# A gated cross-attention and expert layer on eight cores: context and key weights loaded in halves, keys computed by batch pairs, value placements in multiples of 16 rows, new orders on all engines

## The chip, the cores and the metric

One Trainium2 chip, all 8 cores, float32. Each core works on 4 of the 32 batches and has its own copy of the weights; the cores exchange nothing. The time is that of the slowest core, in device microseconds.

## The reference, cut to what matters

```python
# x: (32, 256, 256); ctx_512: (32, 77, 128); 16 heads of width 16
q, k, v = ln(x) @ Wq + bq, ctx @ Wk + bk, ctx @ Wv + bv
attn = softmax(q k^T / 4)                          # per head, over 77 keys
x = x + tanh(g_xattn) * ((attn v) @ Wo + bo)
h = ln(x)
coef = top2_of_8(softmax(h @ router))              # others 0, not renormalised
routed = sum_e coef[e] * (silu(h @ gate[e]) * (h @ up[e])) @ down[e]
shared = (silu(h @ shared_gate) * (h @ shared_up)) @ shared_down
x = x + tanh(g_ffn) * (routed + shared)
```

## The kernel before, in words

Every engine has its own list of steps written out by hand; one call such as `scores(0, 3)` is batch 0, step 3. Steps of different engines are tied by semaphores alone. So the order in each list decides what stands in front of what, and a step that waits holds back all behind it on its engine.

**Loads (SyncE, SP below).** SP issues all transfers: rows of batch 0, the constants (the identity for transposes, the biases), the context `cT` of all four batches (77 rows each, side by side: 308 columns), the key weights `wk` (4 groups of 128 columns), value, query weights, the output bias, rows of batch 1, the output weights, the router, and the first three of six pieces of expert weights. Then come the placements (L235 to L246, `spread_values`), the rows of batches 2 and 3, and the last three pieces.

**Start (TensorE, PE below).** `keep_warm(62)` runs 62 matmuls on zeros. `keys(g)` (L340) is one matmul for head group g and all four batches; the halves of the result go through ScalarE (`keys_hi`, L539) and VectorE (`keys_lo`, L719). `turn_x` transposes the normed rows, `queries(b)` projects them, `values(h)` (L348) computes the values of two batches, which ScalarE copies to `vn` (`values_out`). `bias_through_wo` (L302) multiplies the value bias by the output weights, into a bank of `ps_gu`.

**Placements.** The value rows of the 8 heads of a half stand one head after the other in 616 rows, in 5 blocks of 128 partitions (`vbd`), each head in its own columns and the rest zero. A head of 77 rows is copied there by one or two transfers from SBUF to SBUF, 12 in all, of 77, 51, 26, 77, 25, 52, 76, 1, 77, 50, 27 and 77 rows of 136 numbers. `attend(b, t)` waits for all twelve.

**Attention.** For each batch 8 steps `scores(b, s)` (4 head groups times two row halves), a maximum on VectorE (`maxima`), 4 exponentials on ScalarE (ACT below; `exps`, L585), transposes (`turn_p`), copies (`probs_out`), `attend`, `normalise`, `turn_o`, `out_proj`, `residual`. GpSimd (POOL) spreads the keys (`keys_spread`) before the scores of a batch.

**Experts.** `turn_x2`, `x2_hi`, `x2_lo` give the rows for `gate_up(b, m)` (12 matmuls, L466) and `down(b, m)` (6 matmuls, L490), 10 chunks for each batch. `route(b)` gives the coefficients. The weights are split in a high part on ScalarE (`weights_hi(n)`, L648) and a low part on VectorE (piece 0) or POOL (`weights_lo(1)` to `(5)`). Steps of the experts of one batch stand between steps of the attention of the next.

Of the kernel before, what the change touches and what calls it, by code (L numbers as in the profile page):

```python
# [74 lines left out]
def build(nc, x, ctx_in, consts_in, bo_in, wq_in, wk_in, wv_in, wo_in, wr_in, wg_in, wu_in, wd_in, out):  # L75
    with ExitStack() as ctx:
# [220 lines left out]
        def _(pe):  # L297
# [42 lines left out]
            def keys(g):  # L340

                pe.wait_ge(l_c, 16)
                pe.wait_ge(l_wk, 16)
# [159 lines left out]
            scores(1, 5); turn_p(1, 0, 1); turn_p(1, 0, 2); attend(1, 0); turn_x2(0); scores(1, 6); scores(1, 7)
            turn_p(1, 1, 0); gate_up(0, 0); gate_up(0, 1); turn_p(1, 1, 1); turn_p(1, 1, 2); route(0)
            gate_up(0, 2); attend(1, 1); turn_coefs(0); down(0, 0); turn_x(2); gate_up(0, 3); queries(2)
            turn_o(1); gate_up(0, 4); scores(2, 0); scores(2, 1); out_proj(1); scores(2, 2); down(0, 1)
            gate_up(0, 5); scores(2, 3); scores(2, 4); turn_p(2, 0, 0); gate_up(0, 6); down(0, 2); turn_p(2, 0, 1)
            scores(2, 5); turn_p(2, 0, 2); down(0, 3); gate_up(0, 7); down(0, 4); turn_x2(1); gate_up(0, 8)
            gate_up(0, 9); route(1); scores(2, 6); down(0, 5); scores(2, 7); down(0, 6); attend(2, 0)
            turn_coefs(1); down(0, 7); turn_p(2, 1, 0); turn_x(3); gate_up(1, 0); queries(3); turn_p(2, 1, 1)  # L510
            down(0, 8); turn_p(2, 1, 2); gate_up(1, 1); scores(3, 0); scores(3, 1); down(0, 9); gate_up(1, 2)
            scores(3, 2); gate_up(1, 3); attend(2, 1); gate_up(1, 4); turn_o(2); down(1, 0); gate_up(1, 5)
# [535 lines left out]
```

## Time and profile before

| | |
|---|---|
| runs | 176.34 us median of 3 (176.03 to 178.63) |
| profiled execution | 176.66 us; its slowest core is core 4 |
| span of that core | 174.6 us, which leaves 2.06 us around it |
| spans of the other cores | 171.9 to 173.1 us |
| PE busy | 162.4 us (93%) |
| ACT, POOL, VectorE (DVE) busy | 100.0, 110.9, 96.6 us |
| transfers | 12.11 MB, mean 69 GB/s |

The span runs from a core's first to its last instruction, and all positions below are microseconds from its start. PE's busy share counts pipelined matmuls from start to end; where it stands idle is told by the waits. A row of a timeline reads: start, length, engine, line, operation, what it writes and reads, how many, and in brackets the idle time before it and what ended that.

### The profile page before, as it was taken

Reading aid. Unit: us, or ns where it says so; the run is one execution under the profiler, and the core shown is the slowest. Engines: PE = TensorE matmul, PEld = TensorE weight load, DVE = VectorE, ACT = ScalarE, POOL = GpSimd, SP = SyncE. Lnnn points to the kernel's source line nnn. Section 1 sums busy time; section 2 is a strip of 40 time slices with the busy share of each in tenths; the row PEclk is TensorE's granted clock in tenths of the full one; section 3 lists DMA queues with packets and bytes.
Section 4 is the critical chain, followed back from the end, with each engine's and each line's share of the span. In section 5 each row is a group of like instructions: output and inputs, shape, how many; then the busy total and the mean of one; then the engine's idle time right before and its main releaser. Section 6 shows DMA issues by size and latency. Waiting matters only on the chain.

```text
span 174.6 us, 3733 instructions; the slowest of 8 cores (171.9 to 174.6 us)
## 1 busy us (share of the span) xinstructions
PE 162.4 (93%) x1258; PEld 153.8 (88%) x1258; DVE 96.6 (55%) x298; ACT 100.0 (57%) x298; POOL 110.9 (64%) x142
## 2 busy tenths in 40 slices
PE   7598788777999999999999999999999999999993
PEld 7566577666898999999999999999999999999993
DVE  0126856958559288359467537356646462354342
ACT  2235999998936398685575665844417525333440
POOL 8527354999995267897860984443617857688550
PEclk9969999999999999999999999999999999999999
DMA  5997116900000520000330100000061000610001
GB/s 101 193 303 279 42 30 150 405 20 4 0 0 0 169 79 0 6 2 0 118 128 17 43 0 4 2 0 4 2 242 48 16 0 2 244 57 7 0 0 60
DMA packets 6109, 12.11 MB, mean 69 GB/s; under 512 B 709, under 2 KB 3916, under 8 KB 5580
## 3 DMA queue, kind: packets, MB, share of 16 engines
q1 hardware_dynamic: 6092, 11.89, 21.4%
q8 instruction: 10, 0.16, 0.4%
q14 instruction: 7, 0.06, 0.1%
HBM read 10.47 MB, written 1.08 MB: 66 GB/s over the span
## 4 chain that ended last, share of the span: by engine, by line
PE 74%; DVE 7%; DMA 6%; SPq 6%; issue 2%; ACT 2%; DVEq 0%
PE ps_gu L466 32%; PE ps_d L490 14%; PE ps_c L397 7%; SPq L244 5%; PE ps_c L416 4%; DMA wk<-in_wk 4%; PE ps_s L365 3%; DMA x<-in_x 3%; PE ps_a L336 2%; PE ps_s L490 2%; PE ps_b L384 2%; PE ps_s L344 1%; PE ps_c L384 1%; PE ps_a L428 1%; PE ps_a L320 1%
## 5 line engine op out<-in xcount | busy, mean ns | idle before, releaser
L972 POOL TENSOR_TENSOR h<-hf,h 128x256 fp32r<-128x256 f32 x38 | 27.8, 737 | 15.4 <-ACT h L638 15.2
L466 PE MATMUL ps_gu<-x2T,wg 128*128 128x256 f32 x240 | 36.5, 287 | 0.3 <-issue 0.3
L466 PE MATMUL ps_gu<-x2T,wu 128*128 128x256 f32 x240 | 35.3, 282 | 0.0
L585 ACT ACTIVATE pr<-ps_s,mx 128x77 f32<-128x77 f32 x128 | 30.8, 337 | 7.7 <-DVE mx L737 7.4
L466 PEld LDWEIGHTS ps_gu<-x2T,wg 128*128 128x128 f32 x240 | 31.4, 188 | 0.6 <-issue 0.5
L466 PEld LDWEIGHTS ps_gu<-x2T,wu 128*128 128x128 f32 x240 | 31.6, 188 | 0.0
L490 PE MATMUL ps_d<-wd,h 128*128 128x256 f32 x210 | 31.4, 286 | 0.0
L967 POOL TENSOR_TENSOR hf<-hf,ffn_whole 128x256 f32<-128x256 f32 x32 | 23.4, 736 | 8.6 <-DVE hf L838 7.2
L623 ACT ACTIVATE ffn_whole<-ps_gu 128x256 f32<-128x256 f32 x31 | 11.9, 384 | 29.4 <-PE ps_gu L466 29.3
L490 PEld LDWEIGHTS ps_d<-wd,h 128*128 128x128 f32 x210 | 27.5, 189 | 0.1
L950 POOL TENSOR_TENSOR kbd<-kt,consts 128x616 fp32r<-128x616 f32 x16 | 19.4, 1217 | 11.2 <-DVE kt L721 7.1
L830 DVE SCALAR_TENSOR_TENSOR ffn_whole<-ffn_whole,ps_gu 128x256 f32<-128x256 f32 x31 | 13.0, 418 | 21.1 <-ACT ffn_whole L623 21.0
L838 DVE TENSOR_TENSOR hf<-ps_gu,ffn_whole 128x256 f32<-128x256 f32 x40 | 16.8, 422 | 11.5 <-POOL ffn_whole L959 9.8
L397 PE MATMUL ps_c<-vbd,pT 128*128 128x136 f32 (+1 forms) x160 | 20.1, 279 | 1.4 <-DVE pT L747 1.4
L397 PEld LDWEIGHTS ps_c<-vbd,pT 128*128 128x128 f32 (+1 forms) x160 | 19.2, 188 | 1.9 <-DVE pT L747 1.9
L737 DVE TENSOR_REDUCE mx<-ps_s 128x4 f32<-128x308 f32 x32 | 15.0, 472 | 7.4 <-PE ps_s L365 6.9
L638 ACT CAST h<-hf 128x256 fp32r<-128x256 f32 x40 | 16.1, 406 | 4.7 <-PE ps_s L490 2.4
L365 PE MATMUL ps_s<-kbd,qs 128*128 128x308 f32 x64 | 15.4, 335 | 1.9 <-ACT pr L585 1.3
L959 POOL TENSOR_TENSOR ffn_whole<-ffn_whole 128x256 f32<-128x256 f32 x9 | 6.6, 731 | 12.8 <-ACT ffn_whole L628 12.6
L365 PEld LDWEIGHTS ps_s<-kbd,qs 128*128 128x128 f32 x64 | 9.8, 189 | 4.3 <-DVE qs L730 3.3
L730 DVE SCALAR_TENSOR_TENSOR qs<-ps_a,consts,qs 64x256 fp32r<-64x256 f32 x16 | 7.7, 483 | 6.0 <-ACT qs L575 5.5
L575 ACT ACTIVATE qs<-ps_a,consts 64x256 fp32r<-64x256 f32 x16 | 7.5, 468 | 3.6 <-PE ps_a L336 3.3
(110 smaller groups left out, 243.6 us busy)
## 6 DMA issues: line engine op xcount, KB each, us to landing
ffn_whole<-coef_scratch SPq DMA_DIRECT2D x4, 1024.0 KB, 5.0
ffn_whole<-in_wg SPq DMA_DIRECT2D x2, 640.0 KB, 8.0
ffn_whole<-in_wu SPq DMA_DIRECT2D x2, 640.0 KB, 9.2
ffn_whole<-in_wd SPq DMA_DIRECT2D x2, 640.0 KB, 10.3
x<-in_x SPq DMA_DIRECT2D x4, 256.0 KB, 5.2
out<-x SPq DMA_DIRECT2D x3, 256.0 KB, 2.2
wk<-in_wk SPq DMA_DIRECT2D x1, 256.0 KB, 6.3
wq<-in_wq SPq DMA_DIRECT2D x1, 256.0 KB, 6.1
```

Of the source, the lines that this page charges most:

```text
L365: last = mm(ps_s[:, s % 2, 0:HALF], qs[:, g, t * P:(t + 1) * P], kbd[:, n, g], start=(n == 0), stop=(n == 1))
L397: last = mm(ps_c[:, m * VW:(m + 1) * VW], pT[0:rows, t, at], vbd[0:rows, i, :, m, b], start=(i == 0), stop=(i == NB - 1))
L466: last = mm(ps_gu[:, n_ch % 2, at:at + S], w2[:, w, k, c * P:(c + 1) * P], x2T[:, b % 2, a, k], start=(n == 0), stop=(n == 3 * KD - 1))
L490: last = mm(d_cols(b, t), h2[:, n_ch % HBUF, a, t * P:(t + 1) * P], wd[:, w, column_of(b, m)], start=(m == 0 and n == 0 and (t == 0 or b = ...
L585: last = nc.scalar.activation(pr[:, t, m, at:at + LK], ps_s[:, s % 2, j * LK:(j + 1) * LK], ACT.Exp, bias=mx[:, s, j:j + 1])
L638: nc.scalar.copy(h2[:, n_ch % HBUF, 0], hf[:, n_ch % HBUF]).then_inc(f_hhi, 1)
L737: V.tensor_reduce(mx[:, s], ps_s[:, s % 2, 0:HALF].rearrange("p (j k) -> p j k", j=HPS), AX.X, ALU.max, negate=True).then_inc(a_mx, 1)
L830: V.scalar_tensor_tensor(sg[:, c], th[:, c], 1.0, ps_gu[:, c, 0:S], ALU.add, ALU.mult).then_inc(f_sg_dve, 1)
L838: V.tensor_tensor(hf[:, n_ch % HBUF], ps_gu[:, c, S:2 * S], sg[:, c], ALU.mult).then_inc(f_h, 1)
L950: G.tensor_tensor(kbd[:, :, g].rearrange("p n (j k) -> p n j k", j=HG), kt[:, b, :, g].unsqueeze(2).broadcast_to([P, 2, HG, LK]), key_mask ...
L967: G.tensor_tensor(v, v, coef_rows[b % 2][:, column_of(b, m) - NSH], ALU.mult).then_inc(f_hc, 1)
L972: G.tensor_tensor(h2[:, n_ch % HBUF, 1], hf[:, n_ch % HBUF], f32(h2[:, n_ch % HBUF, 0]), ALU.subtract).then_inc(f_hlo, 1)
```

## The change

1. **Context.** It is loaded in two halves of two batches each, `cT[:, h]`. Each batch has 112 columns: 16 of zeros, its 77, and 19 of zeros.
2. **Key weights.** They are loaded in two halves, two head groups each.
3. **Load order.** Rows of batch 0, context half 0, key weights half 0, constants, key weights half 1, query weights, value weights, rows of batch 1, output bias, context half 1, output weights, router, expert pieces.
4. **Keys by batch pairs.** `keys(h, g)` is a matmul of 154 columns, eight in all. The four of the first pair stand at the start, the four of the second between steps of batches 0 and 1. `keys_hi` and `keys_lo` follow them, also eight each. All but the first two results use the two banks of `ps_gu`.
5. **Values.** They are computed for 112 rows, so each head's 77 rows lie between zero rows, and the column of ones (which gives the sum of a softmax) is copied from a column of the constants that is 1 in the 77 rows and 0 elsewhere. `values` stands behind `queries(0)`.
6. **Placements.** The twelve transfers copy 80, 64, 32, 80, 32, 64, 80, 16, 80, 64, 32 and 80 rows; what they copy beyond a head's rows is zeros.
7. **Value bias.** `bias_through_wo` writes to `ps_d`; `down(0, 0)` waits for its reader instead of `gate_up(0, 0)`.
8. **Orders.** New orders on PE, ACT, DVE and POOL.

```diff
-        cT = sb("cT", [P, B, LK])
+        cT = sb("cT", [P, 2, HB, CROW])
-        vn = sb("vn", [LK, HPM, KD, B, VC])
+        vn = sb("vn", [CROW, HPM, KD, B, VC])
...
+        def key_cols(n):
+            return (ps_gu if n > 1 else ps_s)[:, n % 2, 0:HB * LK]
...
+            def load_context(h):
+                sp.dma_start(cT[:, h].rearrange("p b k -> p (b k)"), ctx_in[h]).then_inc(l_c[h], 16)
+
+            def load_keys(n):
+                own = slice(n * QG // 2, (n + 1) * QG // 2)
+                sp.dma_start(wk[:, own], wk_in[:, own]).then_inc(l_wk[n], 16)
...
-                        sp.dma_start(vbd[r - i * P:e - i * P, i, j].rearrange("p m b c -> p (m b c)"),
-                                     vn[r - j * LK:e - j * LK, j].rearrange("p m b c -> p (m b c)")).then_inc(l_v, 16)
+                        at, rows = r - i * P, -(-(e - r) // 16) * 16
+                        at = min(at, P - rows)
+                        k = i * P + at - j * LK + LEAD
+                        sp.dma_start(vbd[at:at + rows, i, j].rearrange("p m b c -> p (m b c)"),
+                                     vn[k:k + rows, j].rearrange("p m b c -> p (m b c)")).then_inc(l_v, 16)
...
             load_batch(0)
+            load_context(0)
+            load_keys(0)
             sp.dma_start(consts[:], consts_in).then_inc(l_consts, 16)
-            sp.dma_start(cT[:].rearrange("p b k -> p (b k)"), ctx_in).then_inc(l_c, 16)
-            sp.dma_start(wk[:].rearrange("p g c -> p (g c)"), wk_in).then_inc(l_wk, 16)
+            load_keys(1)
+            sp.dma_start(wq[:], wq_in).then_inc(l_wq, 16)
             sp.dma_start(wv[:], wv_in).then_inc(l_wv, 16)
-            sp.dma_start(wq[:], wq_in).then_inc(l_wq, 16)
+            load_batch(1)
             sp.dma_start(bo_gained[:], bo_in).then_inc(l_bo, 16)
-            load_batch(1)
+            load_context(1)
             sp.dma_start(wo[:], wo_in).then_inc(l_wo, 16)
...
-                pe.wait_ge(a_klo, 3)
                 for m in range(KD):
-                    last = mm(ps_gu[:, 0, 0:D], bv_rows[:, m], wo[:, m], start=(m == 0), stop=(m == KD - 1))
+                    last = mm(ps_d[:, 0:D], bv_rows[:, m], wo[:, m], start=(m == 0), stop=(m == KD - 1))
...
+            def keys(h, g):
+
+                n = QG * h + g
+                pe.wait_ge(l_c[h], 16)
+                pe.wait_ge(l_wk[g // 2], 16)
+                if h:
+                    pe.wait_ge(a_klo, n - 1)
+                mm(key_cols(n), wk[:, g], cT[:, h, :, LEAD:LEAD + LK], start=True, stop=True).then_inc(a_k, 1)
...
-                    last = mm(bank[0:LK, (b % 2) * D:(b % 2 + 1) * D], cT[:, b], wv[:], start=True, stop=True)
+                for n in range(HB):
+                    last = mm(bank[0:CROW, n * D:(n + 1) * D], cT[:, h, n], wv[:], start=True, stop=True)
...
-                        pe.wait_ge(w_bsum, 1)
+                        pe.wait_ge(a_klo, 2 * QG)
...
-                if m == 0 and b > 0:
-                    pe.wait_ge(f_acc, TPB * b)
+                if m == 0:
+                    pe.wait_ge(*((f_acc, TPB * b) if b > 0 else (w_bsum, 1)))
...
-            keep_warm(62); keys(0); keys(1); keys(2); turn_x(0); values(0); values(1); queries(0); keys(3)
...
+            keep_warm(62); keys(0, 0); keys(0, 1); keys(0, 2); turn_x(0); keys(0, 3); queries(0); values(0)
+            values(1); scores(0, 0); scores(0, 1); bias_through_wo(); scores(0, 2); turn_p(0, 0, 0); scores(0, 3)
...
+                dve.wait_ge(l_consts, 16)
+                V.tensor_copy(vn[:, :, :, :, DK:VC].rearrange("k j m b c -> k (j m b c)"),
+                              consts[0:CROW, CS_ROW:CS_ROW + 1].broadcast_to([CROW, HPM * KD * B])).then_inc(w_vones, 1)
...
+                    pool.wait_ge(a_klo, QG * (b // HB) + g + 1)
```

**SP's first loads**, from the first transfer on. Before:

```order
L232 DMA x<-in_x 128x2x256
L249 DMA consts<-in_consts 128x150
L250 DMA cT<-in_ctx 128x308
L251 DMA wk<-in_wk 128x512
L252 DMA wv<-in_wv 128x256
L253 DMA wq<-in_wq 128x512
L254 DMA bo_gained<-in_bo 128x256
```

Changed:

```order
L243 DMA x<-in_x 128x2x256
L246 DMA cT<-in_ctx 128x224
L250 DMA wk<-in_wk 128x256
L272 DMA consts<-in_consts 128x151
L250 DMA wk<-in_wk 128x256
L274 DMA wq<-in_wq 128x512
L275 DMA wv<-in_wv 128x256
L243 DMA x<-in_x 128x2x256
L277 DMA bo_gained<-in_bo 128x256
L246 DMA cT<-in_ctx 128x224
L279 DMA wo<-in_wo 128x512
```

The first keys need the second and third transfer now, where they needed the third and fourth. The second context half is the tenth.

**PE from the first keys to the first scores** (`cT,wk` keys, `consts,xh` turn_x, `wv,cT` values, `xT,wq` queries, `kbd,qs` scores). Before:

```order
L344 MATMUL ps_s<-cT,wk 128x308 x2
L344 MATMUL ps_gu<-cT,wk 128x308
L320 MATMUL ps_a<-consts,xh 128x128 x4
L354 MATMUL ps_b<-wv,cT 77x256 x2
L354 MATMUL ps_c<-wv,cT 77x256 x2
L336 MATMUL ps_a<-xT,wq 128x256 x4
L365 MATMUL ps_s<-kbd,qs 128x308 x4
```

Changed:

```order
L369 MATMUL ps_s<-cT,wk 128x154 x2
L369 MATMUL ps_gu<-cT,wk 128x154
L342 MATMUL ps_a<-consts,xh 128x128 x4
L369 MATMUL ps_gu<-cT,wk 128x154
L358 MATMUL ps_a<-xT,wq 128x256 x4
L378 MATMUL ps_b<-wv,cT 112x256 x2
L378 MATMUL ps_c<-wv,cT 112x256 x2
L389 MATMUL ps_s<-kbd,qs 128x308 x4
```

The queries moved ahead of the values, which now stand right before the first scores.

**ACT up to the rows for the experts of batch 0** (`pr` exponentials, `xh` the norm of a batch, `oT` attended_out, `wg`, `wu` weight pieces, `pT` probs_out, `kt` keys, `x2h` and `x2T` the second norm and x2_hi of batch 0). Before:

```order
L551 ACTIVATE xh<-x,shift,rstd 128x256 x2
L600 COPY oT<-ps_b 128x512
L585 ACTIVATE pr<-ps_s,mx 128x77 x8
L648 CAST wg<-ffn_whole 128x2x640
L594 COPY pT<-ps_b 128x512
L648 CAST wu<-ffn_whole 128x2x640
L585 ACTIVATE pr<-ps_s,mx 128x77 x4
L560 ACTIVATE x2h<-x,shift,rstd 128x256 x2
L585 ACTIVATE pr<-ps_s,mx 128x77 x4
L606 CAST x2T<-ps_a 128x512
```

Changed:

```order
L625 COPY oT<-ps_b 128x512
L610 ACTIVATE pr<-ps_s,mx 128x77 x8
L619 COPY pT<-ps_b 128x512
L567 ACTIVATE kt<-ps_gu,consts 128x2x77 x2
L673 CAST wg<-ffn_whole 128x2x640
L610 ACTIVATE pr<-ps_s,mx 128x77 x4
L585 ACTIVATE x2h<-x,shift,rstd 128x256 x2
L610 ACTIVATE pr<-ps_s,mx 128x77 x4
L631 CAST x2T<-ps_a 128x512
L673 CAST wu<-ffn_whole 128x2x640
```

The norm of batch 2 and weight piece 4 moved behind `x2T`; keys of the second pair came in front of it.

## Rows read from the trace of the kernel before

**Rows 1.** Spans and granted clock of all cores: the two slowest

```profile
core 3: 173.1 us, clock 1.000
core 4: 174.6 us, clock 0.990
```

**Rows 2.** Core 4 by stretches: busy time, instructions, last three columns PEclk, DMA share, GB/s

```profile
8.66:18.77 10.11, 9.50 (x36) 6.76 (x36) 5.24 (x16) 5.32 (x13) 4.79 (x7) 0.83 0.79 257
18.77:47.09 28.32, 22.85 (x152) 19.06 (x151) 20.02 (x51) 26.68 (x81) 21.91 (x19) 1.00 0.30 99
56.81:171.40 114.59, 114.58 (x930) 113.14 (x931) 61.99 (x192) 60.47 (x189) 70.64 (x101) 1.00 0.13 45
```

**Rows 3.** Core 3 by stretches, same columns (PE, PEld, DVE, ACT, POOL busy)

```profile
8.37:16.80 8.43, 7.83 (x36) 5.80 (x36) 5.42 (x16) 5.32 (x12) 4.79 (x7) 1.00 0.95 306
16.80:45.10 28.30, 22.97 (x152) 19.05 (x150) 20.41 (x51) 26.68 (x80) 21.86 (x19) 1.00 0.36 104
```

**Rows 4.** Timeline of core 3, 8 to 17 us: keys to the first exponentials

```profile
8.37 1.27 PE L344 MATMUL ps_s<-cT,wk 128*128 128x308 f32 x4 [1.43 <-DMA wk<-in_wk]
10.00 0.60 PE L320 MATMUL ps_a<-consts,xh 128*128 128x128 f32 x4
10.64 0.69 DVE L717 COPY xT<-ps_a 128x512 f32<-128x512 f32 x1 [0.18 <-PE ps_a L320]
11.50 0.60 ACT L536 COPY vn<-ps_b 77x512 f32<-77x512 f32 x1 [0.78 <-PE ps_b L354]
12.17 1.89 PE L336 MATMUL ps_a<-xT,wq 128*128 128x256 f32 x8
14.09 0.47 ACT L575 ACTIVATE qs<-ps_a,consts 64x256 fp32r<-64x256 f32 x1 [1.14 <-PE ps_a L336]
15.18 0.20 ACT L652 CAST wr<-wr_whole 128x16 fp32r<-128x16 f32 x1
15.41 0.52 ACT L542 ACTIVATE kt<-ps_gu,consts 128x308 fp32r<-128x308 f32 x1
16.80 1.84 ACT L585 ACTIVATE pr<-ps_s,mx 128x77 f32<-128x77 f32 x8
```

**Rows 5.** DMA issues of core 3: count, KB each, us from issue to landing

```profile
wq<-in_wq SPq DMA_DIRECT2D x1, 256.0 KB, 6.8
cT<-in_ctx SPq DMA_DIRECT2D x1, 154.0 KB, 5.4
```

**Rows 6.** Timeline of core 3, SP: issues by start and length

```profile
1.73 0.43 SPq L250 DMA_DIRECT2D cT<-in_ctx  x1
3.15 0.43 SPq L253 DMA_DIRECT2D wq<-in_wq  x1
12.98 9.55 SPq L244 DMA_DIRECT2D vbd<-vn  x12
22.57 1.07 SPq L232 DMA_DIRECT2D x<-in_x  x2
```

**Rows 7.** Chain of waits of core 4: the first and the eighth placement, start and length

```profile
14.95 0.95 SPq L244
20.63 0.64 SPq L244
```

**Rows 8.** Timeline of core 3, PE: the first attend

```profile
24.69 0.51 PE L397 MATMUL ps_c<-vbd,pT 128*128 128x136 f32 x3
```

**Rows 9.** Groups by line on ACT, core 4, 18.7 to 46.3 us: busy, mean ns, idle before

```profile
L585 ACT ACTIVATE pr<-ps_s,mx 128x77 f32<-128x77 f32 x56 | 13.3, 350 | 1.4 <-DVE mx L737 1.3
L648 ACT CAST wu<-ffn_whole 128x1280 fp32r<-128x1280 f32 x2 | 2.6, 1276 | 0.0
L551 ACT ACTIVATE xh<-x,shift,rstd 128x256 f32<-128x256 f32 x4 | 2.2, 629 | 0.0
```

**Rows 10.** Timeline of core 4, 33 to 47 us, POOL: low parts of the weights

```profile
33.43 4.20 POOL L977 TENSOR_TENSOR wu<-ffn_whole,wu 128x1280 fp32r<-128x1280 f32 x1
44.32 2.91 POOL L977 TENSOR_TENSOR wg<-ffn_whole,wg 128x1280 fp32r<-128x1280 f32 x1
```

More of the change, by code:

```diff
@@ L503, in _ @@
[L503 to L512, printed above, removed]
@@ L523, in _ @@
-            gate_up(3, 9); down(3, 5); down(3, 6); down(3, 7); down(3, 8); down(3, 9)
+            keep_warm(62); keys(0, 0); keys(0, 1); keys(0, 2); turn_x(0); keys(0, 3); queries(0); values(0)
+            values(1); scores(0, 0); scores(0, 1); bias_through_wo(); scores(0, 2); turn_p(0, 0, 0); scores(0, 3)
+            turn_x(1); keys(1, 0); keys(1, 1); scores(0, 4); turn_p(0, 0, 1); scores(0, 5); turn_p(0, 0, 2)
+            queries(1); scores(0, 6); scores(0, 7); attend(0, 0); turn_p(0, 1, 0); keys(1, 2); turn_p(0, 1, 1)
@@ new lines, in _ @@
+            scores(1, 0); turn_p(0, 1, 2); scores(1, 1); attend(0, 1); scores(1, 2); turn_o(0); scores(1, 3)
+            out_proj(0); turn_p(1, 0, 0); scores(1, 4); keys(1, 3); turn_p(1, 0, 1); scores(1, 5); turn_p(1, 0, 2)
+            attend(1, 0); turn_x2(0); scores(1, 6); turn_p(1, 1, 0); scores(1, 7); route(0); gate_up(0, 0)
+            gate_up(0, 1); turn_p(1, 1, 1); turn_p(1, 1, 2); turn_coefs(0); gate_up(0, 2); turn_x(2); gate_up(0, 3)
+            queries(2); gate_up(0, 4); attend(1, 1); scores(2, 0); gate_up(0, 5); scores(2, 1); turn_o(1)
@@ new lines, in _ @@
+            down(0, 0); gate_up(0, 6); scores(2, 2); scores(2, 3); down(0, 1); out_proj(1); scores(2, 4)
+            turn_p(2, 0, 0); gate_up(0, 7); down(0, 2); gate_up(0, 8); turn_p(2, 0, 1); turn_p(2, 0, 2); down(0, 3)
+            turn_x2(1); scores(2, 5); down(0, 4); gate_up(0, 9); turn_p(2, 1, 0); down(0, 5); down(0, 6); route(1)
+            gate_up(1, 0); gate_up(1, 1); down(0, 7); scores(2, 6); scores(2, 7); turn_coefs(1); down(0, 8)
+            gate_up(1, 2); attend(2, 0); turn_x(3); gate_up(1, 3); turn_p(2, 1, 1); down(0, 9); turn_p(2, 1, 2)
@@ new lines, in _ @@
+            queries(3); attend(2, 1); scores(3, 0); gate_up(1, 4); down(1, 0); turn_o(2); down(1, 1); scores(3, 1)
+            scores(3, 2); gate_up(1, 5); out_proj(2); scores(3, 3); gate_up(1, 6); scores(3, 4); turn_p(3, 0, 0)
+            gate_up(1, 7); turn_p(3, 0, 1); down(1, 2); down(1, 3); down(1, 4); gate_up(1, 8); scores(3, 5)
+            turn_x2(2); gate_up(1, 9); turn_p(3, 0, 2); route(2); scores(3, 6); down(1, 5); turn_p(3, 1, 0)
+            gate_up(2, 0); scores(3, 7); down(1, 6); attend(3, 0); turn_coefs(2); gate_up(2, 1); turn_p(3, 1, 1)
@@ L526, in _ @@
+            gate_up(3, 6); gate_up(3, 7); down(3, 3); down(3, 4); gate_up(3, 8); gate_up(3, 9); down(3, 5)
+            down(3, 6); down(3, 7); down(3, 8); down(3, 9)
         @block.scalar
@@ new lines, in _ @@
+            gains_tanh(); values_out(0); queries_hi(0, 2); queries_hi(0, 3); values_out(1); exps(0, 0); exps(0, 1)
+            norm(1); exps(0, 2); exps(0, 3); probs_out(0, 0); wr_hi(); exps(0, 4); exps(0, 5); weights_hi(0)
+            queries_hi(1, 0); keys_hi(1, 0); exps(0, 6); exps(0, 7); queries_hi(1, 1); queries_hi(1, 2)
+            probs_out(0, 1); weights_hi(1); weights_hi(2); exps(1, 0); queries_hi(1, 3); keys_hi(1, 1)
+            bias_gained_out(); exps(1, 1); attended_out(0); exps(1, 2); exps(1, 3); probs_out(1, 0); keys_hi(1, 2)
@@ L1036 @@
     x, context = np.asarray(x), np.asarray(ctx_512)
-    own = [{"x": np.ascontiguousarray(x[c * B:(c + 1) * B]), "ctx": np.ascontiguousarray(context[c * B:(c + 1) * B].reshape(B * LK, DC).T),
+    own = [{"x": np.ascontiguousarray(x[c * B:(c + 1) * B]), "ctx": halves(context[c * B:(c + 1) * B]),
             **every_core} for c in range(NCORES)]
```

212 lines of the change are left out of this document (101 added, 111 removed).

## The prediction

> **What bounds the kernel now.** I read the spans and clocks of all cores first, since the slowest core sets the time. Core 4 takes 174.6 us at a mean clock of 0.990; the next takes 173.1 at 1.000 [rows 1]. So two things are to be forecast: what the change does to a core that keeps its clock, and whether some core still loses it.
>
> The stretches come next. On core 4, from 56.81 us to 171.40, PE is busy for 114.58 of 114.59 us at clock 1.00 [rows 2]: nothing is to be won there, and a new wait there costs its full length. From the first exponentials (18.77) to the first expert matmul (47.09) ACT is busy for 26.68 of 28.32 us, PE for 22.85 [rows 2]. Core 3 needs 28.30 us for the same stretch with the same 26.68 of ACT [rows 3], although it begins 1.97 us earlier. So this stretch is ACT's, it has a fixed length, and it slides with its start.
>
> Ahead of it lies the start. On core 3 PE waits for the key weights until 8.37 and reaches the first exponentials 8.43 us later [rows 3, 4]. On core 4 the same part takes 10.11 us at a mean granted clock of 0.83 [rows 2]: PE stood idle until 8.66 there and then ran part of it at 1.2 instead of 2.4 GHz. Difference: 1.68 us.
>
> SP is the fourth thing to see. Twelve placements take it 9.55 us, 0.8 each [rows 6], and what is behind them (batches 2 and 3, three weight pieces) waits.
>
> **The change, part by part,** for core 3, a late core that keeps its clock.
>
> *Keys.* All four groups wait for the last of 256 KB now. By the order of the queue the bytes up to the old context are 256 + 75 + 154 = 485 KB, landed at 1.73 + 5.4 = 7.1 us [rows 5, 6]; up to the old key weights 741 KB, landed at 8.2 (PE starts at 8.37 [rows 4]). The first key half is now at 256 + 112 + 128 = 496 KB, so 7.15 us; the second, behind the constants, at 700 KB, so about 8.0. The third key matmul needs it, and `turn_x(0)` stands behind that. Three keys took 1.63 us for 308 columns (8.37 to 10.00 [rows 4]), so one of 154 takes 0.27: `turn_x` starts at 8.4, 1.6 earlier than 10.00. Bounds: 7.5 if the second half comes as early as the first, 9.2 if both halves come at 8.2 and three keys follow.
>
> *Queries ahead of values.* From `turn_x` to the end of `xT` are 1.33 us (10.00 to 11.33 [rows 4]); the queries started only at 12.17 because the values stood in front. Now they start at 8.4 + 1.45 = 9.85, 2.3 earlier. Their weights must be there: 956 KB, between 741 at 8.2 and 1125 at 3.15 + 6.8 = 9.95 [rows 5, 6], so 9.2. Slack 0.65.
>
> *Queries to exponentials.* Before: 12.17 to 16.80, 4.63 us; the last 2.7 of it is ACT with four `queries_hi`, gains, a router cast (0.20) and a key copy (0.52) [rows 4]. Now two value copies (0.60 each [rows 4]) stand there for those two: +0.5, less what was idle, so 5.0 us. The exponentials start at 14.85 instead of 16.80: **-1.95 us**.
>
> *The ACT stretch.* Removed from it: the norm of batch 2 (2 x 0.55 of busy time, 4 took 2.2) and one weight piece (1.28) [rows 9], 2.4 us. Added: the router cast, 0.2, and four `keys_hi` of 154 columns. 77 columns take 0.35 [rows 9], 308 take 0.52 [rows 4]; in between 0.41, four 1.6. Net **-0.6 us** (bounds: -0.8 and -0.1 with the rows' ends). `route(0)` stands ahead of the first expert matmul now and not behind it, which moves work and adds none. I let the 1.3 us that ACT waited for maxima stay [rows 9]; that they go is the upper end of my range.
>
> *Placements.* They start when `values_out(1)` ends, at 14.85 instead of 12.98 [rows 6], while `attend(0, 0)` comes earlier: 24.69 was 7.9 us behind the first exponentials [rows 3, 8], so it wants them at 22.75. One took 0.64 to 0.95 us, whatever its rows: the eighth, of one row, 0.64; the first, of 77, 0.95 [rows 7]. Two loads of 128 partitions right behind them took 1.07 together, 0.53 each, and the loads of the start 0.43 [rows 6]. I take 0.53: 128 is a multiple of 16 as all placements are now. Then they are issued by 14.85 + 6.4 = 21.2. Landing took at most 24.69 - 22.57 = 2.1 [rows 6, 8], so 23.3 at the latest; I price the half microsecond at nothing, as ACT has other work there. Bounds: 0.43 (issued by 20.0) and 0.80 (24.4).
> The Trainium skill, "DMA: Bandwidth & Descriptors", section "Why a DMA increments its semaphore by 16 and not by 1", says a transfer uses the largest number of engines up to 16 that divides its slowest dimension, and that the sequencer itself writes the rest of the semaphore: 77 rows would use 11, 128 or 80 rows 16. The trace agrees in so far as all transfers of 128 partitions here are issued faster than any placement; it shows no placement of a multiple of 16.
>
> *What lies beside.* The four later key matmuls, `ones`, the wider `cT`, the bias in `ps_d`: on PE and DVE while ACT is busy; PE has 5.5 us idle in that stretch [rows 2]. If ACT were not the bound, eight matmuls of half width would cost four more weight loads. Loads of batches 2 and 3: batch 2 is used later now. The stretch from 56.81 on has the same matmuls: nothing.
>
> *The clock.* The first keys come at 7.2 instead of 8.4 to 8.7, so PE's first idle time shrinks to about half a microsecond. I take it that no core drops: the slowest core is then one like core 3.
>
> **Sum.** 173.1 - 1.95 - 0.6 = 170.5 us of span, plus the 2.06 us around it: **172.6 us**. Against the profiled execution (176.66) that is -4.1: 2.55 of the change's own work and 1.5 from the clock (174.6 - 173.1). The median of the runs, 176.34, is 0.3 below the profiled one; 172.6 is 2.1% below it.
>
> **Rivals.**
> 1. *A core still loses its clock.* For it: between the first keys and the queries PE has only 1.5 us of work in 2.7 us, in three pieces. Against: core 3 idled for 1.43 us there and kept it [rows 1, 4], and the idle pieces are shorter now. Price 1.68: 174.3 us.
> 2. *The placements stay slow.* At 0.80 they are issued by 24.4 and land by 26.5, 3.7 behind 22.75. ACT has other work for about 1 us, then waits for transposes behind `attend(0, 0)`: +2.7, 175.3 us. For it: a placement of a single row costs 0.64, so not the rows but the kind (SBUF to SBUF) may set the price.
> 3. *POOL holds the experts of batch 0.* `gate_up(0, 5)` needs weight piece 4 and a product by POOL behind it. Going through both orders step by step I find POOL about 1.2 us ahead of PE there, an estimate. One low part took 4.20 us, another 2.91 [rows 10]. If the three in between take 4.2, POOL is 3.9 later, PE waits 2.7, with nothing to get it back in the full stretch [rows 2]: 175.3 us. Any other wait of the new orders there has the same form, from 0.5 us up.
> 4. *Slower than before: the second context half.* `values(1)` stands ahead of `scores(0, 0)` and needs the tenth transfer, 1585 KB. At the pace from 741 to 1125 KB (4.6 us per 1000 KB) it lands at 12.0; PE gets there at 9.85 + 2.6 = 12.45. Each microsecond later moves scores, exponentials and placements alike. If it lands 2 us after PE gets there or later, that is an idle time as long as the one that core 4 had, and the clock's 1.68 comes on top: 172.6 + 2.1 + 1.7 = 176.4. So from a landing at 14.6 on the change is slower. Against: that is 2.6 us behind the pace.
> 5. *More than forecast.* ACT's 1.3 us of waits go: 171.3; with the second key half landing as early as the first (another 0.9) 170.4.
> 6. *Halves cost more than they give.* A transfer pays for its latency each time. Then the first keys come no earlier than 8.2 and the queries gain 1.6 instead of 2.3: 173.3. The same page of the Trainium skill, section "Rules for kernel authors", advises to merge small transfers, since under 64 KB one pays mostly overhead; halves here have 112 and 128 KB. The trace speaks against much loss: the latencies of neighbours overlap, 1.1 us from one landing to the next where each took 5.4 or more [rows 4 to 6].
>
> **How the numbers follow.** My forecast 0.42 (own range 171.6 to 173.6), rival 1 0.14, rival 2 0.12, rival 3 0.12, rival 4 0.04, rival 5 0.09, rival 6 0.07. The range from 170.4 to 175.3 leaves out rival 4, the upper parts of 2 and 3 and a bit below 5. A measurement here tells about 2% from no change: faster means below 172.8, slower above 179.9. Faster: 0.6 of the forecast (0.25), rival 5 (0.09), and a good part of rivals 1 and 3 where only a part of the price is paid and another term gains (0.12): 0.46. Slower needs rival 4 with several microseconds more: 0.02. Within 2%: 0.52.
>
> **What would show it.** Right: first keys at 7.2 and the exponentials near 14.9 on a late core; a placement's issue at about 0.5; ACT busy for about 26.1 us from the first exponentials to the first expert matmul, which starts near 43.5, after `route(0)`; all clocks at 1.000; PE without waits after it. Wrong: a stretch at clock 0.5 behind the first keys; placements at 0.76; `attend(0, 0)` waiting for a transfer; PE waiting for POOL or DVE between 50 and 60 us; `values(1)` waiting for the context.

## The result and the profile after

The changed kernel takes **191.51 us** (median of 4 runs, 190.56 to 191.91) against 176.34: 1.081 times the kernel before, 95% interval 1.069 to 1.093, so slower. The forecast of 172.6 (170.4 to 175.3) missed by 18.9 us and on the wrong side. The profiled execution took 191.84 us, of which 190.1 is the span of core 6. Executions in which cores of one die or of both ran at a mean clock below 0.9, or that took over 1.5% more than the fastest of the same kernel, are left out of all medians and comparisons of this document.

From the page of the changed kernel: its span, the busy time of each engine, and two rows in 40 slices of 4.75 us.

```profile
span 190.1 us, 3780 instructions; the slowest of 8 cores (184.4 to 190.1 us)
PE 165.7 (87%) x1266; PEld 158.6 (83%) x1266; DVE 108.3 (57%) x302; ACT 100.2 (53%) x302; POOL 110.5 (58%) x142
...
PE   7787939898804999999949999999999998999994
...
PEclk9999988999965799999987999999999999999999
```

Where core 4 of before had PE full from 56.81 us on [rows 2], PE stands still here in slices 12 and 13 (digits 0 and 4) and again in slice 21, and the granted clock is low in the slices of each gap and right behind it. What PE waited for (sum, times, longest):

```profile
PE ps_c L408 <- DVE on L784: 8.2, 2, 8.0
PE ps_a L498 <- DVE coef L849: 3.8, 2, 3.1
PE ps_c L421 <- DMA vbd<-vn: 3.0, 1, 3.0
PE ps_gu L369 <- DMA wk<-in_wk: 1.3, 1, 1.3
```

The first two are new and nearly the same on all eight cores (8.1 to 8.5 us, and 3.8, on core 4 2.9): `turn_p(1, 1, 1)` waits for `normalise(1, 0)` (L784), `turn_coefs(1)` for the coefficients of batch 1. In the changed order of DVE `normalise(1, 0)` stands behind `top2(0); coefs(0)`. Those two work on tensors of 16 numbers a partition. The timeline of DVE on core 6 (start, length):

```profile
49.74 2.13 DVE L826 TENSOR_TENSOR ex<-lg,top 128x16 f32<-128x16 f32 x1
51.79 0.16 DVE L828 CAST topf<-topi 128x16 f32<-128x16 uint32 x1
51.98 1.15 DVE L831 TENSOR_TENSOR hot<-consts,topf 128x16 f32<-128x16 f32 x2
53.06 0.15 DVE L838 TENSOR_REDUCE esum<-ex 128x2 f32<-128x16 f32 x1
53.17 2.75 DVE L840 TENSOR_TENSOR hot<-hot 128x16 f32<-128x16 f32 x1
55.84 0.15 DVE L842 RECIPROCAL einv<-esum 128x2 f32<-128x2 f32 x1
55.95 2.80 DVE L844 TENSOR_TENSOR ex<-ex,hot 128x16 f32<-128x16 f32 x1
58.86 0.17 DVE L849 TENSOR_TENSOR coef<-ex,einv 128x16 f32<-128x16 f32 x1
```

And POOL and PE of the same core:

```profile
48.89 2.95 POOL L1005 TENSOR_TENSOR wd<-ffn_whole,wd 128x1280 fp32r<-128x1280 f32 x1
51.80 1.23 POOL L978 TENSOR_TENSOR kbd<-kt,consts 128x616 fp32r<-128x616 f32 x1
52.99 2.90 POOL L1005 TENSOR_TENSOR wg<-ffn_whole,wg 128x1280 fp32r<-128x1280 f32 x1
55.85 2.88 POOL L1005 TENSOR_TENSOR wu<-ffn_whole,wu 128x1280 fp32r<-128x1280 f32 x1
...
59.81 1.08 PE L408 MATMUL ps_c<-consts,pr 128*128 128x128 f32 x4 [7.96 <-DVE on L784]
```

The reader is to see the ends: 51.87 beside POOL's 51.84, 53.13 beside 53.03, 55.92 beside 55.89, 58.75 beside 58.73. Each long DVE instruction ends when POOL's does. The reduction and the reciprocal between them take 0.15 us as ever. From 59.81 to 63.00 the clock is half (PE, PEld, DVE, ACT, POOL busy, then PEclk):

```profile
59.81:63.00 3.19, 3.19 (x15) 3.02 (x16) 1.78 (x5) 1.05 (x3) 0.00 (x0) 0.50 0.01 1
```

In the kernel before, the same routing met the key rows, then an idle POOL, and one product of 0.77 us at its end. Its timeline, core 3:

```profile
49.45 2.40 POOL L950 TENSOR_TENSOR kbd<-kt,consts 128x616 fp32r<-128x616 f32 x2
52.50 0.77 POOL L972 TENSOR_TENSOR h<-hf,h 128x256 fp32r<-128x256 f32 x1 [0.66 <-ACT h L638]
...
50.78 1.10 DVE L801 TENSOR_TENSOR ex<-lg,top 128x16 f32<-128x16 f32 x1
51.80 0.16 DVE L803 CAST topf<-topi 128x16 f32<-128x16 uint32 x1
...
52.29 0.17 DVE L815 TENSOR_TENSOR hot<-hot 128x16 f32<-128x16 f32 x1
...
52.78 0.52 DVE L824 TENSOR_TENSOR coef<-ex,einv 128x16 f32<-128x16 f32 x1
```

So two instructions of that kernel already showed it: 1.10 us for 16 columns, ending at 51.88 with POOL's key rows (51.85), and 0.52 us, ending at 53.30 with POOL's product (53.27).

### The profile page after: what moved, and what is told of

Its sections match the earlier page's. It is cut to its first block, busy times and chain, and to the rows that moved or that the text cites. A ratio compares the mean times of both kernels' runs of the same rounds, so it can differ in the third digit from the quotient of the medians.

```text
span 190.1 us, 3780 instructions; the slowest of 8 cores (184.4 to 190.1 us)
## 1 busy us (share of the span) xinstructions
PE 165.7 (87%) x1266; PEld 158.6 (83%) x1266; DVE 108.3 (57%) x302; ACT 100.2 (53%) x302; POOL 110.5 (58%) x142
## 4 chain that ended last, share of the span: by engine, by line
PE 59%; DVE 15%; issue 5%; SPq 5%; DMA 5%; ACT 5%; POOL 5%; DVEq 0%; ACTq 0%; POOLq 0%
PE ps_gu L490 23%; PE ps_c L421 11%; PE ps_d L514 9%; SPq L265 4%; DMA wk<-in_wk 3%; PE ps_a L358 3%; PE ps_c L440 3%; DVE hot L840 2%; DVE ex L844 2%; DVE hot L831 2%; PE ps_s L514 2%; PE ps_c L408 2%; POOL h L1000 2%; DMA vbd<-vn 2%; PE ps_s L389 2%
## 5 line engine op out<-in xcount | busy, mean ns | idle before, releaser
L490 PE MATMUL ps_gu<-x2T,wg 128*128 128x256 f32 x240 | 37.7, 294 | 0.0
L490 PE MATMUL ps_gu<-x2T,wu 128*128 128x256 f32 x240 | 36.3, 289 | 0.0
L490 PEld LDWEIGHTS ps_gu<-x2T,wg 128*128 128x128 f32 x240 | 32.7, 196 | 0.2
L490 PEld LDWEIGHTS ps_gu<-x2T,wu 128*128 128x128 f32 x240 | 32.6, 196 | 0.0
L978 POOL TENSOR_TENSOR kbd<-kt,consts 128x616 fp32r<-128x616 f32 x16 | 20.6, 1302 | 8.6 <-PE ps_s L389 4.4
L421 PE MATMUL ps_c<-vbd,pT 128*128 128x136 f32 (+1 forms) x160 | 21.9, 294 | 4.1 <-DMA vbd<-vn 3.0
L863 DVE TENSOR_TENSOR hf<-ps_gu,ffn_whole 128x256 f32<-128x256 f32 x40 | 16.6, 420 | 14.9 <-POOL ffn_whole L987 11.0
L421 PEld LDWEIGHTS ps_c<-vbd,pT 128*128 128x128 f32 (+1 forms) x160 | 21.0, 203 | 4.9 <-issue 3.2
L663 ACT CAST h<-hf 128x256 fp32r<-128x256 f32 x40 | 16.3, 409 | 16.4 <-DVE hf L863 6.6
L762 DVE TENSOR_REDUCE mx<-ps_s 128x4 f32<-128x308 f32 x32 | 14.8, 470 | 7.4 <-PE ps_s L389 7.1
L600 ACT ACTIVATE qs<-ps_a,consts 64x256 fp32r<-64x256 f32 x16 | 7.5, 469 | 11.6 <-PE ps_a L358 11.3
L408 PE MATMUL ps_c<-consts,pr 128*128 128x128 f32 x32 | 5.4, 295 | 8.4 <-DVE on L784 8.2
L408 PEld LDWEIGHTS ps_c<-consts,pr 128*128 128x128 f32 x32 | 3.8, 149 | 9.2 <-issue 8.5
```

The lines of the kernel that those rows point to most:

```text
L408: last = nc.tensor.transpose(p_bank(c)[0:rows, n * P:(n + 1) * P], pr[:, t, m, i * P:i * P + rows], ident)
L421: last = mm(ps_c[:, m * VW:(m + 1) * VW], pT[0:rows, t, at], vbd[0:rows, i, :, m, b], start=(i == 0), stop=(i == NB - 1))
L490: last = mm(ps_gu[:, n_ch % 2, at:at + S], w2[:, w, k, c * P:(c + 1) * P], x2T[:, b % 2, a, k], start=(n == 0), stop=(n == 3 * KD - 1))
L663: nc.scalar.copy(h2[:, n_ch % HBUF, 0], hf[:, n_ch % HBUF]).then_inc(f_hhi, 1)
L762: V.tensor_reduce(mx[:, s], ps_s[:, s % 2, 0:HALF].rearrange("p (j k) -> p j k", j=HPS), AX.X, ALU.max, negate=True).then_inc(a_mx, 1)
L863: V.tensor_tensor(hf[:, n_ch % HBUF], ps_gu[:, c, S:2 * S], sg[:, c], ALU.mult).then_inc(f_h, 1)
```

## The experiments

**Theory P**: a DVE instruction that reads two tensors of SBUF stands still while a POOL instruction runs; the new orders put the routing beside POOL's long low parts. **Rivals**: the new orders make PE late whatever an instruction takes (Q, called O in the expectations of 1 and 2); the loads, halves and zero rows cost the time (S).

**1. POOL's low parts in four pieces.** Each `weights_lo` of POOL is four instructions of a quarter of the columns; all else as changed.

```diff
-                G.tensor_tensor(ffn_pieces[n][2], whole(n), f32(ffn_pieces[n][1]), ALU.subtract
...
+                for i in range(4):
...
+                    last = G.tensor_tensor(cut(dst), cut(src), cut(hi), ALU.subtract)
```

> The changed kernel, with each of POOL's five low parts of the weights (2.9 us each) cut into four instructions of a quarter of the columns. Theory P (an instruction of DVE with two inputs in SBUF waits until the POOL instruction running beside it has ended): the four waits of 2 to 2.8 us in the routing of batch 0 shrink to 0.7 us or less each, the coefficients are there 5 to 6 us earlier, the half clock behind that wait shrinks with it, and the time falls from 191.5 to about 185. Theory O (the new orders put the routing in front of what PE waits for, and the sizes on POOL don't matter): the long waits stay and the time stays at 191 to 192.

184.81 us (3 executions), 6.7 less. The longest wait for `normalise(1, 0)` fell from 8.0 to 2.6 us. Those for the coefficients stayed at 3.8 in sum on most cores: the routing of batch 1 runs beside key products of 1.2 us and other products of 0.7 to 1.3 us, which were not cut. Groups on DVE, mean ns second to last, for the changed kernel and then for this one:

```profile
L840 DVE TENSOR_TENSOR hot<-hot 128x16 f32<-128x16 f32 x4 | 4.4, 1092 | 0.0
L844 DVE TENSOR_TENSOR ex<-ex,hot 128x16 f32<-128x16 f32 x4 | 4.3, 1067 | 0.0
```

```profile
L840 DVE TENSOR_TENSOR hot<-hot 128x16 f32<-128x16 f32 x4 | 2.4, 592 | 0.0
L844 DVE TENSOR_TENSOR ex<-ex,hot 128x16 f32<-128x16 f32 x4 | 2.3, 563 | 0.0
```

Instructions that were not touched became half as long: the length of the POOL instruction beside them sets theirs.

**2. `normalise(1, 0)` ahead of the routing.**

```diff
-            maxima(1, 7); top2(0); coefs(0); normalise(1, 0); gate(0, 0);
+            maxima(1, 7); normalise(1, 0); top2(0); coefs(0); gate(0, 0);
```

> The changed kernel, with normalise(1, 0) on DVE ahead of top2(0) and coefs(0) instead of behind them; nothing else. Theory O in its simple form (PE's wait of 8 us in front of turn_p(1, 1, 1) is a matter of what stands behind the routing on DVE): that wait goes, and 5 us or more with it, to 186. Theory P: PE gets through turn_p(1, 1, 1) at once and then waits in front of turn_coefs(0) for the same slow coefficients, 6 us or more instead of 3; the time stays within 1.5 us of 191.5.

190.35 us, in a single execution. The wait moved: on core 0, at a mean clock of 0.963, PE now waits for the coefficients, 9.0 us in three waits, the longest 5.2; in the changed kernel that core waited 8.5 us for `normalise` and 3.8 for coefficients. This order alone does not cure it.

**3. The new structure with the orders of before.** Halves, key pairs, zero rows and placements of 16 rows stay; the four tables of calls are those of before, with the eight keys put where the four stood or where their buffers are free.

```diff
-            keep_warm(62); keys(0, 0); keys(0, 1); keys(0, 2); turn_x(0); keys(0, 3); queries(0); values(0)
+            keep_warm(62); keys(0, 0); keys(0, 1); keys(0, 2); turn_x(0); values(0); values(1); queries(0); keys(0, 3)
```

> The changed kernel's loads, halves, key pairs, zero rows and placements with the order tables of the kernel before on all engines; the four keys of the second pair stand where the changed orders have them. If the new orders are the cause of the loss (both P and O say so): no wait of 8 us, DVE's small instructions at 0.2 to 1.2 us, and 176 to 179 us, with what placements and the context's second half cost on top. If the parts themselves (loads, placements, padded values) are the cause: 185 us or more.

176.06 us (174.76 to 176.78): the loss is all in the orders, and S falls. No PE wait is over 1.7 us. Core 0 had that one, for the second half of the key weights, and was the only core whose clock fell in the profiled execution:

```profile
core 0: 175.0 us, clock 0.979
core 1: 171.4 us, clock 1.000
```

**4. Placements of 77, 51, 26, ... rows** in the changed kernel.

> The changed kernel with placements of the row counts of the kernel before (77, 51, 26, ...), all else as changed. Theory D (transfers in multiples of 16 rows are issued faster and that matters): placements take 0.76 us each again instead of 0.59, are done about 1 to 2 us later, attend(0, 0) waits that much longer, 192.5 to 194 us. Rival: issue and landing trade off, and the time stays within 0.5 us of 191.5, since the wait behind the routing comes later and takes it in.

Its total, 205.92 us, is among those left out and is not read. The trace up to 30 us can be: the twelve placements took 9.55 us of SP as in the kernel before [rows 6], and `attend(0, 0)` waited 2.9 to 3.0 us on every core. Experiment 7 repeats it where the total can be read.

**5. The routing's small tensors in PSUM.** A second copy of the logits, the indices as floats, one of the two one-hot tensors and the masked exponentials lie in columns 256 to 319 of `ps_a`, which nobody uses between `route` and `turn_coefs`. No DVE instruction of the routing reads two tensors of SBUF then, or copies from SBUF to SBUF. The orders and POOL's instructions are those of the changed kernel.

```diff
-        topf = sb("topf", [P, TPB, 8])
-        hot = sb("hot", [P, 2, TPB, E])
+        lgp, topf, hot0, exh = (ps_a[:, S + n * TPB * 8:S + (n + 1) * TPB * 8].rearrange("p (t e) -> p t e", t=TPB)
+                                for n in range(4))
...
+                V.tensor_reduce(lgp, both, AX.X, ALU.add)
                 V.tensor_reduce(lg[:], both, AX.X, ALU.add).then_inc(f_lg, 1)
```

> The changed kernel, but the routing's small tensors (a second copy of the logits, the indices as floats, one of the two one-hot tensors, the masked exponentials) lie in 64 columns of ps_a that are free then, so that none of the routing's VectorE instructions reads two tensors of SBUF; orders and POOL's instructions stay. Theory P (a VectorE instruction with two inputs in SBUF stands still for as long as the POOL instruction beside it runs): the means of ex, hot, ex*hot and coef fall from 0.62 to 1.09 us to 0.2 to 0.5, PE's waits of 8.2 us at turn_p(1,1,1) and of 3.8 us at turn_coefs go but for 1 to 2 us in all, and with the half-clock stretches that follow them the kernel takes 177 to 181 us. Rival Q (the orders themselves, the sequence of VectorE's steps, make PE late whatever an instruction takes): still 187 or more, with waits of over 4 us at the same places. Rival R (POOL slows every VectorE instruction, whatever it reads): the means stay near 1 us and the time at 190 to 192.

**175.24 us** (8 executions; 175.3 over all ten; 1.000 of the kernel before, 0.996 to 1.003): 16.3 us less, a little below the 177 that P gave. The timelines of POOL and DVE, core 2:

```profile
47.62 2.94 POOL L1009 TENSOR_TENSOR wd<-ffn_whole,wd 128x1280 fp32r<-128x1280 f32 x1
...
48.58 0.15 DVE L830 TENSOR_TENSOR ex<-ps_a,top 128x16 f32<-128x16 f32 x1
48.69 0.18 DVE L832 CAST ps_a<-topi 128x16 f32<-128x16 uint32 x1
...
49.19 0.18 DVE L844 TENSOR_TENSOR ps_a<-ps_a,hot 128x16 f32<-128x16 f32 x1
...
49.41 0.18 DVE L848 TENSOR_TENSOR ps_a<-ex,ps_a 128x16 f32<-128x16 f32 x1
49.69 0.17 DVE L853 TENSOR_TENSOR coef<-ps_a,einv 128x16 f32<-128x16 f32 x1
```

The whole routing runs while one low part of 2.94 us is under way, and nothing stands still. PE's waits for `normalise` (L787 here) are 0.7 us in two pieces, and there are none for coefficients. Q falls, as the order is the same; so does rival R of the expectation, as POOL runs the same instructions beside it. The subtraction that became `ex<-ps_a,top` still writes to SBUF, so for it the place of an input decides. The account nearly closes: core 6 of the changed kernel waited 8.2 + 3.8 = 12.0 us, 11.3 more than here, and had PE busy for 165.7 us against 161.4 on core 2 here, 4.3 more for the same number of matmuls, which I put down to the half clock behind the waits. Together 15.6, where the two spans differ by 16.6 (190.1 and 173.5); core 6 also began its exponentials 1.3 us later (16.09 and 14.76).

**6. Is it enough by itself? The kernel before with its low parts late.** Only POOL's order is changed: pieces 2, 3 and 4 move so that two of them run beside the routing of batch 0.

```diff
-            keys_spread(1, 3); weights_lo(1); weights_lo(2); keys_spread(2, 0); inv_std2(0); biased(1)
-            weights_lo(3); keys_spread(2, 1); wr_lo(); weights_lo(4); keys_spread(2, 2); keys_spread(2, 3)
+            keys_spread(1, 3); weights_lo(1); keys_spread(2, 0); inv_std2(0); biased(1)
+            keys_spread(2, 1); wr_lo(); weights_lo(2); keys_spread(2, 2); keys_spread(2, 3); weights_lo(3); weights_lo(4)
```

> The kernel before, with POOL's order alone changed: the low parts of pieces 2, 3 and 4 (2.9 us each) come one behind the other after the key rows of batch 2, so that they run beside the routing of batch 0 instead of ahead of it. Theory P: the routing's instructions with two inputs in SBUF last as long as POOL's, its chain of 3.3 us becomes 6 to 9 us, PE waits 2 to 5 us for the coefficients of batch 0, and the kernel takes 178 to 182 us. Rival (the loss needs the changed VectorE order or the new layout, or low parts late for gate_up(0, 5) only): chain unchanged, 176 to 177.5 us.

178.88 us in a single execution; in it all eight cores lie at 175.3 to 176.8, where the kernel before has 171.9 to 174.6. PE waited 2.7 us for the coefficients. POOL and DVE, core 4:

```profile
50.20 2.92 POOL L977 TENSOR_TENSOR wg<-ffn_whole,wg 128x1280 fp32r<-128x1280 f32 x1
53.07 2.91 POOL L977 TENSOR_TENSOR wu<-ffn_whole,wu 128x1280 fp32r<-128x1280 f32 x1
...
52.01 1.14 DVE L801 TENSOR_TENSOR ex<-lg,top 128x16 f32<-128x16 f32 x1
53.08 2.94 DVE L803 CAST topf<-topi 128x16 f32<-128x16 uint32 x1
```

The old structure gets a loss of the same kind from POOL's order alone, about 3 us and not 15, with two low parts beside the routing. The cast has a single input, in SBUF, and stood still as well; in experiment 5, where it writes to PSUM, it took 0.18.

**7. Placement rows, again,** as in 4 but on the kernel of experiment 5.

```diff
-                        at, rows = r - i * P, -(-(e - r) // 16) * 16
-                        at = min(at, P - rows)
+                        at, rows = r - i * P, e - r
```

> The changed kernel with the routing in PSUM (175.3 us), its placements cut back to the rows of before (77, 51, 26, ... instead of multiples of 16). Theory: the 12 placements take 9.55 us of SP again instead of 8.2 on most cores (0.65 to 0.95 each instead of 0.6), the last lands 1.2 to 1.4 us later, attend(0, 0) waits 2.9 us on every core instead of on one or two, and every core then runs a stretch at half clock: 1 to 2.5 us slower, 176.3 to 178 us. Rival (the multiples of 16 are worth nothing, the slowest core's odd placement decides either way): within 0.5 us of 175.3.

176.08 us (8 executions) against 175.24. The placements took SP 9.55 us on every core, instead of 8.1 to 9.2, `attend(0, 0)` waited 2.9 to 3.0 us instead of 0.4 to 2.9, and seven of eight cores have a clock of 0.99 or below and 173.2 us or more, where experiment 5 had two such clocks and one such span. The multiples of 16 are worth about 0.8 us here. The ratios to the kernel before, 1.004 (1.001 to 1.007) and 1.000 (0.996 to 1.003), overlap at their ends, so that rests on the waits and spans as well.

**8. `values_out(1)` earlier on ACT,** on top of 5.

```diff
-            gains_tanh(); values_out(0); queries_hi(0, 2); queries_hi(0, 3); values_out(1); exps(0, 0)
+            gains_tanh(); values_out(0); values_out(1); queries_hi(0, 2); queries_hi(0, 3); exps(0, 0)
```

> The changed kernel with the routing in PSUM, and ScalarE's values_out(1) ahead of queries_hi(0, 2) and (0, 3), so that the placements start 0.9 us earlier (13.9 instead of 14.8 us). Theory: attend(0, 0)'s wait for them (1.6 us, 2.9 on the slowest core) shortens by 0.9, fewer cores lose clock behind it; scores(0, 2), which waits for POOL's key rows until 15.9, stays: 174 to 175 us. Rival (SP's issue runs on at its own pace, or the later queries hold scores(0, 2)): 175.3 or more.

**172.27 us** (4 executions; 172.42 over all five), 0.981 of the kernel before (0.977 to 0.986), below what was expected; whether it is 2% faster stays open. The placements start 0.6 to 1.6 us earlier on seven of the eight cores (from 14.76 to 14.06 on core 2). Core 1 waited 2.2 us for the second key half, started them 1.8 us later, and had the only clock below 1.000 (0.988).

**9. Zeros multiplied in both gaps,** on top of 8: 10 products behind `keys(0, 1)`, 14 ahead of `attend(0, 0)`.

```diff
+            keep_warm(62); keys(0, 0); keys(0, 1); keep_warm(10); keys(0, 2); turn_x(0); keys(0, 3); queries(0); values(0)
...
+            queries(1); scores(0, 6); scores(0, 7); keep_warm(14); attend(0, 0); turn_p(0, 1, 0); keys(1, 2); turn_p(0, 1, 1)
```

> The same, and zeros multiplied in two places where PE stood still: 10 products behind keys(0, 1) and 14 ahead of attend(0, 0), into columns of ps_d that nothing reads. Theory: no core's clock falls, all spans are 170 to 171, the time is 172 to 173 us, which is what the prediction had for this change without the contention. Rival (the clock falls elsewhere on one of the eight cores, near 40 us for instance): 173.5 to 175 us.

**172.21 us** (172.05 to 173.66), 0.984 (0.980 to 0.988): the same within the interval. In the profiled execution all spans are 169.5 to 170.4 and no clock is below 0.997; in one of the six, that of 173.66 us, a core still fell to 0.990.

**10 to 12. The structure with the old orders, and PSUM in the kernel before.** The kernel of experiment 3 with 20 products of zeros behind `keys(0, 1)`; the same with the routing in PSUM; the kernel before with the routing in PSUM.

> New loads, key pairs, zero rows and multiples of 16 with the orders of before (which took 176.06 us), and 20 more products of zeros behind keys(0, 1), so that PE does not stand still until the second half of the key weights lands (1.7 us on the slowest core, whose clock then fell to 0.979 where the others kept 1.000 and were 3.5 us shorter). Theory: core 0 keeps its clock and falls to the others' 171.5 to 172.5 of span, so 173 to 174.5 us. Rival (the half of the key weights or the values arrive late on core 0 whatever PE does): 175.5 to 176.5 us; slower than that if the zeros push back the keys of the cores whose half lands early.

> The same with the routing's small tensors in ps_a as well. Theory P: the routing's first subtraction, which beside POOL's keys took 0.9 us, takes 0.2, the four chains get 0.5 to 1 us shorter each; PE waits for none of them by over 1 us in these orders, so the time is within 0.7 us of the kernel without it, rather below. Rival: PSUM makes the small instructions dearer and the second reduction adds 0.2 us each time: 0.5 to 1 us above it.

> The kernel before with the routing's small tensors in PSUM and nothing else. Its routing of batch 0 stood beside POOL's key rows and lost 0.9 us in one subtraction; PE waited for no coefficient by over 0.3 us. Theory: 0 to 0.8 us faster, 175 to 176.3 us, so the new loads hold the rest of what 173.93 us gained. Rival (all of the gain of 173.93 us comes from PSUM): 174 us.

174.76 us (0.997, 0.994 to 1.000), 173.93 us (0.991, 0.988 to 0.994) and 174.94 us (0.996, 0.993 to 0.999). The first is a little slower than expected, and in its profiled execution core 0 still ran at 0.989. With the old orders PSUM gives 0.7 to 1.1 us beside either set of loads. The new loads and the zeros together give about 1.0; without the zeros (experiment 3) the new loads gave nothing that can be told. The new orders give another 1.7 by the medians (173.93 to 172.21), 1.2 by the ratios, once the routing no longer reads two tensors of SBUF beside POOL; the earlier `values_out(1)` and the other placing of the zeros are in that number.

## Why the prediction was wrong

**The step that failed** is the one that costed the orders past the first expert matmul: "`route(0)` stands ahead of the first expert matmul now and not behind it, which moves work and adds none", and "The stretch from 56.81 on has the same matmuls: nothing". It counted PE's work and not what the routing behind `route(0)` would stand beside. The matmuls are the same; the chain on DVE between them grew from 3.3 us (50.00 to 53.30 on core 3 of before) to 10.1 (48.94 to 59.03 on core 6), because its instructions of 0.2 us meet three low parts and one key product of POOL. The routing of batch 1 was held up in the same way. Price of both: 16.3 us by experiment 5.

The row was on record: the same low part took 4.20 us and 2.91 us [rows 10]. I took the spread as a property of POOL's instruction and made a range of it. It is the other side of this contention. The same core of the kernel before ran this beside the 4.20 us, which start at 33.43:

```profile
33.36 1.49 DVE L858 TENSOR_TENSOR wg<-ffn_whole,wg 128x1280 fp32r<-128x1280 f32 x1
```

DVE, with two SBUF inputs, started first and ended at 34.85; from there to POOL's end at 37.63 are 2.78 us, about the 2.91 of an undisturbed low part. Two rows of the changed kernel agree: POOL's two key products took 3.65 us from 43.94 on, against 2.40 in other places, beside a DVE subtraction of two SBUF tensors (44.66, 1.84 us).

The Trainium skill, "SBUF — State Buffer", section "SBUF: two separate sides", states the rule that I left out: DVE and GpSimd share one pair of ports as an exclusive lock, taken for a whole instruction by whoever starts first, and DVE needs it for two SBUF inputs (against a GpSimd instruction that reads SBUF) or in a two-port mode. The trace agrees: 0.2 us became up to 2.8 us (rows of 53.17 and 55.95 above), while reductions and reciprocals stayed at 0.15, and where DVE started first POOL took 4.20. That it is this port was not measured apart; that the place of the operands decides was (experiment 5).

**Rival 3** had the place (50 to 60 us) and POOL as the holder, and said that any other wait there has the same form. The signs of being wrong named "PE waiting for POOL or DVE between 50 and 60 us", and that came. The rival had the wrong waiter (`gate_up(0, 5)` for a weight piece) and less than a quarter of the size (+2.7 for 12.0 of waits), and it left out that PE's clock fell to half behind these waits: about 4.3 us on top. The full stretch had made me write that a wait there "costs its full length"; here it cost more.

**Keys.** First keys 6.99 for 7.15. The second half landed near 8.9 on core 6, not 8.0, so `turn_x` started at 9.37 for 8.4: 0.2 beyond the bound of 9.2 that I had given. Exponentials at 14.8 to 16.1 by core for 14.85. Core 7, where PE did not wait for the second half, started them at 14.77: the term was right for such a core, and mis-sized by up to 1.2 us for the others.

**Placements.** 0.59 each for 0.53, so near; but on every core one of the twelve took longer, 0.93 to 1.98 us. On core 6 it was the fifth, from the chain of waits (start, length):

```profile
18.00 0.59 SPq L265
18.64 1.58 SPq L265
20.25 0.59 SPq L265
```

The twelve took 7.8 to 9.0 us by core for 6.4 (0.04 us lies between two of them as well; in experiment 5 the longest was 2.20 us, on core 2). From the end of the last issue to `attend(0, 0)` it was 1.4 to 2.5 us for "at most 2.1", and `attend(0, 0)` waited 0.7 to 3.0 us. Priced at nothing, this was worth about 3.0 us: 175.24 to 172.27 by starting them mostly 0.6 to 1.6 us earlier (experiment 8). That is more than the shift, which I put down to the half clock behind the wait, 4.21 us instead of 2.57 for one `attend` on the slowest core of experiment 5. Rival 2 ("the placements stay slow") had this in its full form; what happened is a part of it. With the rows of before no issue took over 0.95 us (experiment 7). Why one in twelve takes 0.3 to 1.4 us more (1.6 in experiment 5) stays open.

**The clock.** "I take it that no core drops" was wrong in the changed kernel (0.954 to 0.972 on all cores) for the reason above. In experiment 9, with the gaps filled, it holds in five of six executions.

**ACT stretch and the rest.** From first exponentials to first expert matmul the forecast had 14.85 to about 43.5. Experiment 9 has, on core 1, 14.65 and 43.45. So the length of this stretch was sized well, though ACT was busy for 27.0 us of it and not for 26.1. That its 172.21 us lie near the forecast of 172.6 is in part luck and does not confirm the sum: that kernel has the routing in PSUM, an earlier `values_out(1)` and zeros in two gaps, none of which was forecast. In the changed kernel itself the gain was eaten before the routing began (first expert matmul at 44.5 to 48.8 us against 44.4 to 47.1 before) and then overrun. One slip changes nothing: the bytes up to the second context half are 1580 KB, not 1585.

## What to carry to other kernels

A reordering is costed by pairs: for each DVE instruction that it moves, ask where its operands lie and which POOL instruction runs beside it, and give a DVE instruction with two SBUF inputs, or a cast from SBUF to SBUF, the length of what POOL has left. Short steps that PE waits for keep one operand in PSUM, or POOL's long work is cut or put elsewhere. A range like 2.91 to 4.20 us for one and the same instruction is a question to ask of the trace before it becomes a bound.

## What the runs showed of the hardware

- Two SBUF inputs of 16 columns took DVE up to 2.80 us beside a POOL subtraction; with one of them in PSUM 0.18 us beside the same subtraction.
- A cast from SBUF to SBUF with one input also stood still, for 2.94 us (experiment 6), and took 0.18 when its output lay in PSUM.
- The other way round, a POOL subtraction that takes 2.91 us by itself took 4.20 beside a DVE subtraction of two SBUF tensors that had started 0.07 us before it.
- A placement of a multiple of 16 rows mostly took 0.57 to 0.60 us to issue, one of 77 rows 0.95 and one of a single row 0.64 [rows 7]; in the changed kernel one in twelve took 0.93 to 1.98 on every core.
- Behind a wait of 7.96 us PE's granted clock was 0.50 for the next 3.19 us; behind one of 2.93 us the first `attend` took 4.21 us instead of 2.57 (experiment 5, cores 2 and 1). It is not so every time: behind 2.98 us on core 3 of experiment 7 it took 2.56.
